# A transformer layer with routed experts: the head of the kernel put in another order, with its work dealt out anew among the engines

### What is the reference?

```python
def attn(x):                                   # H = 16 heads of 8
    qkv = (x @ qkv_w.T + qkv_b).reshape(B, N, 3, H, D)
    q, k, v = (qkv[:, :, i].transpose(0, 2, 1, 3) for i in range(3))
    a = softmax(einsum('bhnd,bhmd->bhnm', q, k) * D ** -0.5, axis=-1)
    return einsum('bhnm,bhmd->bhnd', a, v).transpose(0, 2, 1, 3).reshape(B, N, C) @ proj_w.T + proj_b

def ffn(x):
    probs = sigmoid(x @ W_router)
    topk_probs, topk_idx = top_k(probs, 2)
    topk_probs /= topk_probs.sum(-1, keepdims=True) + 1e-6
    combine = zeros((N, E)).at[arange(N)[:, None], topk_idx].add(topk_probs)
    out = sq_relu(x @ W_sh_up) @ W_sh_down     # sq_relu: square of relu
    for e in range(E):
        out += combine[:, e:e + 1] * (sq_relu(x @ W_up[e]) @ W_down[e])
    return out

xn = layernorm(x)                              # no learned scale or shift
return x + attn(xn) + ffn(xn)
```

### What was edited?

- The first chunk (4 tiles) alone is loaded, measured and normalised by VectorE ahead of the first projection; the statistics of the next 8 tiles follow before iteration -2, those of the last 20 inside it. ScalarE normalises chunks 1 to 4, GpSimd chunks 5 to 7 (before: VectorE 0 to 3, GpSimd 4 to 7).
- The zero fill of `slots` reads the zeroed band buffer `q_bands` (rows of 4 and 8 KB) in place of a buffer of 512 B rows; VectorE clears that buffer. The bands of batch 1 wait for the fill's end.
- The routed experts' down weights are all loaded by SyncE, in iterations 1, 2, 4 and 5 (before: four by ScalarE's queue right behind the zero fill, four by SyncE in iteration 1).
- GpSimd splits the shared expert's up weights (before: ScalarE and VectorE).
- Transposes (`TURN`) and the router's products (`ROUTE`) get slots of their own; the choice and the places have tables over batches 0 to 2 (`CHOOSE`, `PLACE`). Sums of the counts over tiles are made by TensorE with two masks and copied by ScalarE (before: five doubling steps on VectorE).
- Tokens are sent from slot (1, 6) on, nine in each iteration, and results are gathered nine in each iteration (before: eight). Batch 0's sum has a buffer of its own, so it doesn't wait for the sending.

The diff, cut to its core:

```diff
-POOLED = 4
+POOLED = 3
...
@@ -49,10 +49,39 @@
 
 ROUTED_AT = 8
 
-PREPARE = {(-2, 5): 1, (-2, 6): 2, (-2, 7): 3, (-1, 0): 4, (-1, 2): 5, (-1, 4): 6, (-1, 6): 7}
-
-
-FINAL = {9: (None, 0), 10: (1, 2), 11: (3, 4), 12: (5, 6), 13: (7, 8), 14: (9, 10), 15: (11, 12), 16: (13, 14)}
+
+TURN = {(-2, 3): 1, (-2, 5): 2, (-1, 0): 3, (-1, 2): 4, (-1, 4): 5, (-1, 6): 6, (-1, 7): 7}
+ROUTE = {(-2, 2): 0, (-1, 1): 1, (-1, 3): 2, (-1, 4): 3, (-1, 5): 4, (-1, 7): 5, (0, 0): 6, (0, 1): 7}
+
+
+CHOOSE = {(0, 3): (0, 1), (0, 4): (2,), (0, 5): (3,), (0, 6): (4,), (0, 7): (5,), (1, 0): (6,), (2, 0): (7,)}
+PLACE = {(1, 2): 0, (1, 3): 1, (1, 4): 2, (1, 5): 3, (2, 2): 4}
+
+
+FIRST = (1, 6)
+SHARE = (2, 1, 1, 1, 1, 1, 1, 1)
+
+
+EARLY = 1
+
+
+FINAL = {}
+
+
+def spread_finals():
+    fetched, last = 0, 0
+    for slot in range((ROUTED_AT + 1) * SLOTS, B * SLOTS):
+        for n in range(SHARE[slot % SLOTS]):
+            fetched += 1
+            if fetched % 4 == 0 and fetched // 4 <= B:
+                c = fetched // 4 - 1
+
+                last = max(last + 2, slot + 2, (c + 2) * SLOTS)
+                if c < B - 1:
+                    FINAL[divmod(last, SLOTS)] = c
+
...
+                    for e in {1: range(2), 2: range(2, 4), 4: range(4, 6), 5: range(6, 8)}[b]:
                         sp.dma_start(down_w[:, e + 1], w_down[e].rearrange("(c p) d -> p c d", p=P)).then_inc(down_loaded, 16)
...
             tokens(0, 0, 4)
-            tokens(1, 4, 8)
             for k, (dst, src) in enumerate(((wst[:], wqkvT), (rows[0:1, 0:384], bqkv), (rows[0:1, 384:512], bproj),
                                             (wrouter[:], w_router))):
                 sp.dma_start(dst, src).then_inc(weights_loaded[k], 16)
-            tokens(2, 8, 16)
+            tokens(1, 4, 12)
+            tokens(2, 12, 20)
             sp.dma_start(rawsh, w_sup).then_inc(shared_up_loaded, 16)
-            tokens(3, 16, 24)
-            tokens(4, 24, 32)
+            tokens(3, 20, 26)
+            tokens(4, 26, 32)
...
             def bands(c):
                 r = c % 2
                 sp.wait_ge(qk_hi_ready, c + 1)
+                if c == 1:
+
+                    sp.wait_ge(slots_zeroed, 32)
                 wait(sp, scores_T_done, (c - BANDS + 1) * SLOTS)
...
+                for j in range(SLOTS):
+                    if (b, j) in FINAL:
+                        store(FINAL[b, j])
...
-                if b == 1:
-
-                    sp.wait_ge(tile_expert_ready, 2)
-                    for e in range(LATE - 1, E):
+                if b in (1, 2, 4, 5):
+                    if b == 4:
+
+                        sp.wait_ge(tile_expert_ready, 2)
+                    for e in {1: range(2), 2: range(2, 4), 4: range(4, 6), 5: range(6, 8)}[b]:
                         sp.dma_start(down_w[:, e + 1], w_down[e].rearrange("(c p) d -> p c d", p=P)).then_inc(down_loaded, 16)
...
-            store(B - 1)
+            for c in range(len(FINAL), B):
+                store(c)
...
-            nc.gpsimd.memset(q_bands[:].bitcast(F32), 0.0).then_inc(bands_set, 1)
             nc.gpsimd.memset(k_bands[:].bitcast(F32), 1.0).then_inc(bands_set, 1)
-            nc.gpsimd.memset(zeros[:], 0.0).then_inc(zeros_set, 1)
             nc.gpsimd.memset(v_ones[:], 0.0).then_inc(v_ones_set, 1)
             pool.wait_ge(v_ones_set, 1)
...
+            def split(e, src):
+                nc.gpsimd.tensor_copy(up_hi[:, e, :], src).then_inc(up_hi_ready, 1)
+                pool.wait_ge(up_hi_ready, e + 1)
+                nc.gpsimd.tensor_tensor(up_lo[:, e, :], src, up_hi[:, e, :].bitcast(F32), ALU.subtract).then_inc(up_lo_ready, 1)
...
-            pool.wait_ge(rstd_ready, 2)
+
+            pool.wait_ge(same_ready, 1)
+            for h in range(2):
+                nc.gpsimd.tensor_copy(later[:, h, 0:TILES * E].rearrange("p (t e) -> p t e", e=E),
+                                      same[:].unsqueeze(1).to_broadcast([P, TILES, E])).then_inc(later_ready, 1)
+                pool.wait_ge(later_ready, 2 * h + 1)
+                nc.gpsimd.affine_select(out=later[:, h, 0:TILES * E], in_=later[:, h, 0:TILES * E], compare_op=ALU.is_gt, fill=0.0,
+                                        base=-P * h, pattern=[[1, TILES * E]], channel_multiplier=-1).then_inc(later_ready, 1)
+
+            pool.wait_ge(shared_up_loaded, 16)
+            split(0, rawsh)
+
+            pool.wait_ge(rstd_ready, 3)
             for c in range(CHUNKS - POOLED, CHUNKS):
                 for t in range(CHUNK * c, CHUNK * c + CHUNK):
                     ins = nc.gpsimd.tensor_scalar(X[:, t, :], X[:, t, :], mean_var[:, t, 0:1], norms[:, 1, t:t + 1],
                                                   ALU.subtract, ALU.mult)
                 ins.then_inc(pooled_ready, 1)
...
             for b in range(B):
-                if b == 0:
-                    add_bias(0)
-                    split_upper(range(1, 5))
-                if b == 1:
-                    add_bias(1)
+                if b < 2:
+                    add_bias(b)
+                    split_upper(((1, 2, 3), (4, 5))[b])
+                if b == FIRST[0]:
                     pool.wait_ge(places_ready, 2)
                     pool.wait_ge(slots_zeroed, 32)
-                    for sent in range(4):
-                        dispatch(sent)
-                    sent = 4
...
+                    if b in (3, 5, 7) and j == 5:
+                        split_upper((b // 2 + 5,))
+                    for k in range(SHARE[j]):
+                        if FIRST <= (b, j) < (ROUTED_AT + 1, 0) and sent < 2 * TILES:
+                            if k == 0:
                                 after_scores(b, j)
-                            dispatch(n)
-                            sent = n + 1
-                    if b > ROUTED_AT:
-                        after_scores(b, j)
-                        collect(fetched)
-                        fetched += 1
-                if b == 4:
-                    split_upper(range(5, 7))
-                if b == 5:
-                    split_upper(range(7, 9))
...
+                        if b > ROUTED_AT and fetched < 4 * B:
+                            if k == 0:
+                                after_scores(b, j)
+                            collect(fetched)
+                            fetched += 1
             for n in range(fetched, 4 * B):
                 collect(n)
 
@@ -514,26 +567,51 @@
                 act.wait_ge(variances_ready, k)
                 nc.scalar.activation(norms[:, 1, t0:t1], norms[:, 0, t0:t1], ACT.Sqrt).then_inc(roots_ready, 1)
 
-            roots(1, 0, 2 * CHUNK)
+            def standardise(c):
+                for t in range(CHUNK * c, CHUNK * c + CHUNK):
+                    ins = nc.scalar.activation(X[:, t, :], X[:, t, :], ACT.Identity, bias=norms[:, 2, t:t + 1],
+                                               scale=norms[:, 1, t:t + 1])
+                ins.then_inc(scaled_ready, 1)
+
+            def prepare(c):
+                if c == 1:
+                    roots(2, CHUNK, 3 * CHUNK)
+                    act.wait_ge(rstd_ready, 2)
+                    standardise(1)
+                    standardise(2)
+                if c == 3:
+                    roots(3, 3 * CHUNK, TILES)
+                    act.wait_ge(rstd_ready, 3)
+                    standardise(3)
+                    standardise(4)
+                high_part(c)
+
+            roots(1, 0, CHUNK)
             high_part(0)
-            roots(2, 2 * CHUNK, TILES)
             act.wait_ge(bias_ready, 1)
-            act.wait_ge(shared_up_loaded, 16)
-            nc.scalar.activation(up_hi[:, 0, :], rawsh, ACT.Copy).then_inc(up_hi_ready, 1)
 
             def after(b):
                 if b == -2:
-                    act.wait_ge(zeros_set, 1)
-                    half = NT * P // 2
-                    for k in range(2):
-                        act.dma_start(slots[k * half:k * half + half].rearrange("(p t) d -> p t d", p=P),
-                                      zeros[:].unsqueeze(1).to_broadcast([P, NT // 2, D])).then_inc(slots_zeroed, 16)
-                    for e in range(LATE - 1):
-                        act.dma_start(down_w[:, e + 1], w_down[e].rearrange("(c p) d -> p c d", p=P)).then_inc(down_loaded, 16)
-                if b == -1:
+
+                    act.wait_ge(bands_set, 2)
+                    some, all_ = 2 * QUADS * T, NT * D
+                    src = q_bands[:, 1:3].rearrange("p c g t -> p (c g t)").bitcast(F32)
+                    dst = slots.rearrange("(p t) d -> p (t d)", p=P)
+                    act.dma_start(dst[:, 0:4 * some].rearrange("p (n w) -> p n w", w=some),
+                                  src.unsqueeze(1).to_broadcast([P, 4, some])).then_inc(slots_zeroed, 16)
...
+                    if (b, j) in TURN:
+                        prepare(TURN[b, j])
+                    routing(b, j)
 
...
+                                               op1=ALU.mult).then_inc(rstd_ready, 1)
 
```

(217 more changed lines are left out.)

32 lines of the change are left out of this document (10 added, 22 removed).

### Where does the old version spend its time?

The page is one execution under the profiler, slowest core; times in us unless marked ns, Lnnn a source line. Parts: engine busy times, 40 slices in busy tenths (PEclk is TensorE's granted clock), DMA queues, the critical chain, the costliest instruction groups (busy, mean ns, idle before and its releaser), DMA issues.

```text
span 516.5 us, 11969 instructions
## 1 busy us (share of the span) xinstructions
PE 455.5 (88%) x4266; PEld 355.7 (69%) x4267; DVE 341.6 (66%) x662; ACT 255.7 (50%) x410; POOL 175.6 (34%) x202
## 2 busy tenths in 40 slices
PE   0691878779999999969999999999999999999981
PEld 0591854546667667648999999999996666766661
DVE  6931568888888888854555555555547999998642
ACT  1101134547777787743333333333337777877760
POOL 5280340035666787600000000000004545555562
PEclk9999999989999999988999999999999999999997
DMA  7179222116323433231222222222113333342221
GB/s 223 38 204 315 81 68 72 44 43 185 104 70 99 136 109 119 89 100 42 62 62 61 61 61 65 60 65 63 41 30 99 93 90 115 111 124 70 79 61 47
DMA packets 66031, 47.27 MB, mean 92 GB/s; under 512 B 5954, under 2 KB 63300, under 8 KB 65988
## 3 DMA queue, kind: packets, MB, share of 16 engines
q1 hardware_dynamic: 49892, 30.43, 19.4%
q0 software_dynamic: 4736, 10.49, 6.9%
q10 hardware_dynamic: 11360, 5.77, 4.0%
HBM read 18.09 MB, written 15.73 MB: 65 GB/s over the span
## 4 chain that ended last, share of the span: by engine, by line
PE 74%; DVE 14%; ACTq 4%; issue 3%; DMA 2%; POOL 1%; ACT 1%; POOLq 0%; SPq 0%; DVEq 0%
PE pbank L1210 13%; PE obank L1074 11%; PE sbank L1100 10%; DVE maxes L833 6%; PE fbank L1036 4%; PE tbank L953 3%; PE tbank L954 3%; PE tbank L955 3%; PE wbank L1219 3%; PE fbank L1219 3%; PE wbank L1046 3%; ACTq L532 2%; PE wbank L1054 2%; PE fbank L953 2%; PE sbank L1202 2%
## 5 line engine op out<-in xcount | busy, mean ns | idle before, releaser
L833 DVE TENSOR_REDUCE maxes<-sbank 128x4 f32<-128x1024 f32 x128 | 156.8, 1225 | 42.9 <-PE sbank L1100 41.0
L587 ACT ACTIVATE probs<-tbank 128x1024 f32<-128x1024 f32 x128 | 131.1, 1024 | 75.8 <-PE tbank L1105 75.7
L434 POOL DMA_INDIRECT gathered<-results,place_of x64 | 60.8, 950 | 221.4 <-PE tbank L1105 217.7
L1100 PE MATMUL sbank<-k_bands,q_bands 31*128 31x256 f32 x512 | 69.0, 349 | 14.6 <-DVE maxes L833 13.2
L425 POOL DMA_INDIRECT slots<-X,place_of x64 | 62.3, 973 | 56.3 <-PE tbank L1105 26.5
L1100 PEld LDWEIGHTS sbank<-k_bands,q_bands 31*128 31x128 f32 x512 | 41.7, 199 | 51.8 <-DVE maxes L833 39.2
L923 DVE TENSOR_SCALAR out_raw<-tbank 128x512 f32<-128x512 f32 x72 | 49.8, 692 | 41.5 <-PE tbank L955 41.3
L1074 PE MATMUL obank<-probs,v_ones 128*32 128x256 f32 x1024 | 72.0, 401 | 0.0
L1210 PE MATMUL pbank<-down_w,probs 128*128 x576 | 70.3, 275 | 0.5 <-ACT probs L616 0.5
L1210 PEld LDWEIGHTS pbank<-down_w,probs 128*128 128x128 f32 x576 | 67.2, 192 | 0.8 <-issue 0.7
L1105 PE MATMUL tbank<-q_bands,k_bands 32*128 32x256 f32 x512 | 66.7, 339 | 0.5 <-ACT probs L587 0.5
(11 more groups left out here) (151 smaller groups left out, 794.8 us busy)
## 6 DMA issues: line engine op xcount, KB each, us to landing
slots<-zeros ACTq DMA_DIRECT2D x2, 2304.0 KB, 14.9
results<-gathered SPq DMA_DIRECT2D x36, 128.0 KB, 1.8
q_bands<-part_hi SPq DMA_DIRECT2D x32, 128.0 KB
k_bands<-part_hi SPq DMA_DIRECT2D x32, 128.0 KB
relu_T<-slots SPq DMA_DIRECT2D x18, 128.0 KB, 2.1
hidden_T<-slots SPq DMA_DIRECT2D x18, 128.0 KB, 2.1
q_bands<-part_lo SPq DMA_DIRECT2D x16, 128.0 KB
k_bands<-part_lo SPq DMA_DIRECT2D x16, 128.0 KB
```

The source lines that it names most:

```text
L434: pool.indirect_dma_start(out=gathered[:, c % 2, k * TT + t, :], out_offset=None, in_=results, in_offset=bass.IndirectOffsetOnAxis(ap=plac ...
L587: nc.scalar.activation(probs[:, j % 4, :], tbank[:], ACT.Exp, scale=SCALE).then_inc(exps_ready, 1)
L833: nc.vector.tensor_reduce(maxes[:, g // 2, :, 2 * pair:2 * pair + 2, g % 2].rearrange("p t q -> p q t"), sbank[:].rearrange("p (q t k) -> ...
L1100: ins_s = nc.tensor.matmul(sbank[:, (2 * k + t) * T:(2 * k + t + 1) * T], q_bands[q:q + TOP, r1, g, s], k_bands[q:q + TOP, r1, g, :], star ...
```

### How long did it take before?

| | before |
|---|---|
| median of 3 runs | 518.29 us (517.07 to 519.62) |
| the profiled execution's own time | 518.25 us |
| its span in the trace | 516.5 us |
| TensorE matmuls busy | 455.5 us (88%) |
| VectorE busy | 341.6 us (66%) |
| ScalarE busy | 255.7 us (50%) |
| GpSimd busy | 175.6 us (34%) |
| mean granted clock of TensorE | 0.983 of full speed |

### Faster or slower?

Change in run time: -1.8%.

| | before | changed |
|---|---|---|
| median | 518.54 us (10 runs, 516.7 to 519.62) | 509.07 us (10 runs, 505.21 to 512.42) |
| ratio | | 0.9815, 95% interval 0.9775 to 0.9856 |
| profiled execution: own time, span | 518.25, 516.5 us | 510.18, 508.4 us |
| TensorE matmuls busy | 455.5 us | 461.7 us |

The kernel became 9.5 us faster; 31.5 us had been forecast, and 509.07 us lies above the range. The changed kernel's runs differ by 7 us, those of before by 3 us.

A forecast was written before the change was run, and what follows sets the result against it. The prediction took TensorE to bound the kernel, its idle time being what counts. From 518.3 us it took 23 us for the head and 8.5 us for the tail, giving about 487 us, between 476 and 500.

The forecast's parts named there:

- the head: Start of the kernel: earlier first scores, no weight-load stall, relieved VectorE and fewer collisions save about 23 us.
- the tail: After the last attention work: seven of eight row gathers of 1.25 us each move under TensorE's work, saving 8.5 us.
- Its work hardly changes, so what counts is where it idles: TensorE, whole kernel: it bounds the time with nearly unchanged work, so gains are counted from its idle time.
- Earlier first scores: Head: gating the first projection by the first chunk alone brings the first scores about 4 us forward.
- The stall: Head: moving four weight loads to SyncE and filling from longer rows removes TensorE's standstill of 10.39 us, worth 10 us.
- fewer collisions: Iteration of batch 0's maxima, in the head: fewer collisions may give 2 us more.
- VectorE's relief in choosing and placing: Head, 75 to 125 us: ScalarE takes copies, TensorE sums over tiles, the rest spreads over three batches; perhaps 7 us back.
- The strongest way to slower: Head: late zero fill delays batch 1's bands and SyncE's queue, late standardising delays transposes; 522 us, slower given chance 0.02.

### Why was the prediction wrong?

The forecast was 487 us: 23 us from the head and 8.5 us from the tail. Measured were 509.07 us, 9.5 us less than before. (Iterations have eight slots. VectorE's square for the shared expert in slot 4 is the mark used below, and a round is the time from one such mark to the next.)

**Main cause.** The measured gain has the size of one thing, the end of a queue stall; the other gains and losses of the change cancel. In the kernel before, ScalarE's queue hung for 12 us on issuing four weight loads behind the zero fill, and TensorE stood still for 10.4 us. With those four loads alone moved to SyncE, and all else as it was, the kernel took 508.06 us (ratio 0.9791, interval 0.9755 to 0.9827), no more than with the whole change (ratio 0.9815, interval 0.9775 to 0.9856). The remaining new order of the head gave nothing that can be told from the spread of the runs, and the tail gave 2.1 us in the profiles. The rest of the change with the stall left in was not run, so that it nets nothing is a difference of these two kernels.

**The step that failed: "Its work hardly changes, so what counts is where it idles", said of TensorE.** The sum counted idle time as if anything put there were free. But from the start of iteration 0 to slot 4 of iteration 3 TensorE was busy 70.0 in place of 60.4 us, and idle 12.0 in place of 10.4 us: where 7 us were to be won, 11.3 us were lost. Up to about 90 us in this profile TensorE runs at its 1.2 GHz level (products of 256 columns start 0.21 us apart, later 0.11 us), and in iteration -1 and the first half of iteration 0 it is itself the limit: in iteration -1 it is busy 26.9 of 28.5 us after the change. Work put in another order is paid there at full price.

- *Earlier first scores (4 us forecast).* They came 6.8 us earlier. But part of that is work put off: the router's products of two chunks moved from iteration -2 to -1, and those of the last two chunks, 24 in all, to iteration 0, which grew from 22.0 to 27.0 us. With one router product in place of three the kernel took 497.61 us, iteration -1 shrank by 7.3 us and iteration 0 by 3.2 us, with VectorE's busy time unchanged: the products cost what they last.
- *The stall (10 us forecast), with 2 us for fewer collisions.* Right: iteration -1 lost 11.1 us, and TensorE's idle time in it fell from 13.6 to 1.7 us.
- *VectorE's relief in choosing and placing (7 us forecast).* Wrong in sign, and VectorE was hardly relieved: over the same work, from iteration 0 to slot 4 of iteration 3, it was busy 60.9 in place of 61.4 us. The choice can't begin before the last chunk's router product, which now comes in iteration 0, and then the two engines take turns: TensorE's products in the first half, VectorE's choice in the second. In a profile with the same instructions up to iteration 9, in which the clock rose near 71 instead of 90 us, iteration 0 took 27.06 against 27.00 us. In iteration 1 the sums over tiles, taken from VectorE, cost TensorE 5.0 us of counting (1.22, 1.05, 1.91 and 0.86 us at 1.2 GHz); before, counting took 1.97 us, at the end of iteration 0. With its three wide products made twice the kernel took 513.8 us, 4.7 us more than the changed one, but only 1.2 us of this show in iteration 1: the counting lies on the path, and its share of the loss is not measured exactly.
- *The clock, which the forecast leaves out.* In that other profile the 11.3 us lost between the start of iteration 0 and slot 4 of iteration 3 were 7.7 us. So some 3.6 us of them go with the clock, and 7.7 us stay even with the higher clock from about 71 to 78 us and from 85 us on.
- *The tail (8.5 us forecast).* From the last square of the shared expert to the end it became 6.7 us shorter, as seven of eight late gathers moved ahead. The forecast missed the price: from iteration 9 to 14 the rounds grew from 15.7 to 15.9 us each to 16.0 to 17.5 us, 4.6 us together. Their cause is where the new table puts VectorE's expert sums: with the sums in their old slots and the rest as in the change, the rounds were 15.7 to 15.9 us again, also the two in which nine and ten gathers started. But then the tail was 12.3 us, as later sums free the two gather buffers later; and with the last sums set early, VectorE waited 5.0 and 2.6 us for rows. Net 2.1 us.

The strongest way to slower was that bands kept waiting by the fill would hold up the head; its 522 us do not follow from its own words, as a head that loses what the tail gains would leave 518 us. The bands did wait: SyncE stood 16.1 us for the fill and placed those of batch 1 from 34.4 us on. But nothing waited for them, and iteration 0 began at 53 us, with TensorE's scores directly behind the router's products.

**What stays open.** From slot 4 of iteration 1 to that of iteration 3 the change lost 3.0 us. TensorE's idle time there, in which it waits for VectorE, rose from 2.2 to 4.6 us. In the profile without a second fall of the clock it was 4.6 us as well, and 1.5 us of the loss were left; how wait and clock divide it is known no closer. What decides when the clock rises was not tried: with the same instructions it first rose near 90, 71 and 65 us in three profiles. Slot 4 of iteration 9 came at 392.4, 387.8 and 389.1 us in three profiles with the changed kernel's head, so the 7 us between the changed kernel's runs may come from the clock; only one of these runs was profiled, and it is not shown.

### What carries over to other kernels?

- Before counting an engine's idle time as gain, look at the speed at which it works there: TensorE at half rate is busy with work that later costs half, and moving work within such a stretch only moves the time.
- When a change has many parts, price the one with the plainest wait alone: here four loads behind a long fill on one queue were worth the whole net gain.
- Gathers moved out of a tail come back through whoever consumes them in order; where two buffers tie gathers to sums, the tail, the rounds and the waits trade against each other (from slot 4 of iteration 9 to the end 116.0 to 117.4 us in three arrangements, 118.1 us before).
- Compare engines over the same work, not over the same microseconds: a fixed window from 75 to 125 us showed VectorE relieved by 6.1 us, the same work by 0.5 us.

### What did the runs show of the hardware?

- The granted clock in the windows reads 1.00 for 25.29 to 98.86 us, although products of 256 columns there start 0.21 us apart up to 90 us: the low level before the first rise has to be read from the spacing of like products.
- TensorE, busy 26.9 of 28.5 us in iteration -1, stayed at the 1.2 GHz level. Much of that work was transposes, and router products of 8 columns that start 0.21 us apart, as products of 256 columns do at this level.
- The first rise came near 90, 71 and 65 us in three profiles whose instructions are the same up to then. In the run with 28 added products of 256 columns it came at their end, near 71 us.
- Two transfers that filled 4.7 MB in rows of 512 B held ScalarE's queue for 7.4 us, and four loads behind them for 12 us more; the same fill in rows of 4 and 8 KB held it for 0.96 us.
